# Graph network with five GRU steps: idle transposes in the prologue, another order of the prologue, and another plan of side work by step

## The diff under test

Besides the 78 and 36 transposes of the identity, which nothing reads, the change moves weight loads and their transposes in the prologue, moves the low halves of the fused weights and the later adds of chunk 0 on VectorE, gives the pieces of L0 and of the two normalizations other windows, takes the low half of a state at the head of the next step instead of at the end of a step, changes what the later adjacency transposes and the entering transposes wait for, and places the large buffers ahead of the small ones.

```diff
@@ -78,13 +78,13 @@
 
 class Plan:
 
-    ADJ, Y, HA, HB, SA, SB, OA, OB, GATHER, BACK, REST = 2, 3, 4, 5, 6, 7, 8, 9, 10, 12, (13, 14)
-    DEGREES, SCALED, SPREAD = 11, 13, 14
-    ONES = {5: 0, 6: 1, 7: 2, 8: 3}
-    STATS1 = {14: 0, 15: 1, 16: 2, 17: 3}
-    APPLY1 = {15: [(0, 0)], 16: [(0, 1), (1, 0)], 17: [(1, 1), (2, 0)], 18: [(2, 1)], 19: [(3, 0)], 0: [(3, 1)]}
-    STATS2 = {4: 0, 6: 1, 8: 2, 10: 3}
-    APPLY2 = {7: [(0, 0), (0, 1)], 10: [(1, 0), (1, 1)], 11: [(2, 0)], 12: [(2, 1)], 13: [(3, 0)], 14: [(3, 1)]}
+    ADJ, Y, HA, HB, SA, SB, OA, OB, GATHER, BACK, REST = 2, 3, 4, 5, 6, 7, 7, 8, 9, 10, (12, 13)
+    DEGREES, SCALED, SPREAD = 8, 9, 10
+    ONES = {2: 0, 5: 1, 11: 2, 13: 3}
+    STATS1 = {11: 0, 14: 1, 15: 2, 16: 3}
+    APPLY1 = {12: [(0, 0)], 13: [(0, 1)], 15: [(1, 0)], 16: [(1, 1), (2, 0)], 17: [(2, 1), (3, 0)], 18: [(3, 1)]}
+    STATS2 = {3: 0, 4: 1, 6: 2, 7: 3}
+    APPLY2 = {4: [(0, 0)], 5: [(0, 1)], 6: [(1, 0)], 7: [(1, 1)], 9: [(2, 0), (2, 1)], 10: [(3, 0)], 11: [(3, 1)]}
 
 
 HALVES = (range(SB // 2), range(SB // 2, SB))
...
@@ -197,10 +196,10 @@
         P = [ctx.enter_context(nc.psum_tensor(f"p{i}", [128, 512], f32)) for i in range(8)]
         PR, PH, PZ, PI, PT, PG, PL, PM = P
 
-        WF_BANKS = (1, 0, 5, 4, 7)
-
-        ALONE = dict(adj=(P[4], P[5]), y=(P[6], P[7]), ha=(P[0], P[2]), hb=(P[4], P[5]), s=(P[6], P[7], P[0]),
-                     o=(P[2], P[4]), f=P[3])
+        WF_BANKS = (1, 0, 5, 7, 2)
+
+        ALONE = dict(adj=(P[4], P[5]), y=(P[6], P[7]), ha=(P[0], P[3]), hb=(P[4], P[5]), s=(P[6], P[7], P[0]),
+                     o=(P[3], P[4]), f=P[3])
         SHARED = dict(adj=(PL, PM), y=(PL, PM), ha=(PL, PM), hb=(PL, PM), s=(PL, PM, PL), o=(PM, PL), f=PM)
 
         def banks(c):
@@ -216,7 +215,7 @@
         ac_in = [sem(f"ac{c}_in") for c in range(CHUNKS)]
         ac_act_in = sem("ac_act_in")
         ac_pool_in = [sem(f"ac{c}_pool_in") for c in range(2)]
-        wlt_ok = sem("wlt_ok")
+        wit_ok, wlt_ok = sem("wit_ok"), sem("wlt_ok")
         ident_ok, ac_zero, dve_c, pool_c, exp_ok = map(sem, ("ident_ok", "ac_zero", "dve_c", "pool_c", "exp_ok"))
         prep_t, prep_a, prep_f, prep_hi, prep_lo, fw_ok, b_ok = map(sem, (
             "prep_t", "prep_a", "prep_f", "prep_hi", "prep_lo", "fw_ok", "b_ok"))
@@ -281,9 +280,9 @@
             load_adj_rows(sp, 0, SP_ADJ, ac_in[0])
             load_x_rows(sp, 0, XT_SP, xt_in)
             sp.dma_start(w2[:], W2.rearrange("g (c h) d -> h g c d", c=HC)).then_inc(w2_in, 16)
-            load_chunk(sp, 0)
             sp.wait_ge(ac_zero, 2)
             load_adj_rows(sp, 1, TB, ac_in[1])
+            load_chunk(sp, 0)
             sp.wait_ge(y_ps, 2)
             load_x_rows(sp, 1, range(NT), xt_in)
             for c in range(1, CHUNKS):
@@ -330,6 +329,7 @@
             nc.gpsimd.memset(fused[:], 0.0)
             link(nc.gpsimd.memset(minus_half[:], -0.5))
             load_x_rows(pool, 0, XT_POOL, xt_pool_in)
+            pool.dma_start(maskr[:], nodemask).then_inc(mask_in, 16)
 
             def power(c):
 
@@ -412,15 +412,14 @@
 
             power(0)
             spread(0)
-            pool.dma_start(maskr[:], nodemask).then_inc(mask_in, 16)
             pool.wait_ge(ac_zero, 2)
             load_adj_rows(pool, 1, TA, ac_pool_in[1])
             ones(0)
+            power(1)
             ones(1)
-            power(1)
+            deviation1(0)
             ones(2)
             ones(3)
-            deviation1(0)
             deviation1(1)
             for visit in (2, 3):
                 deviation1(visit)
@@ -452,14 +451,14 @@
             act.wait_ge(ac_zero, 1)
             load_adj_rows(act, 0, ACT_ADJ, ac_act_in)
             act.dma_start(fw[:], fusion_w.partition_broadcast(128)).then_inc(fw_in, 16)
-            act.dma_start(wir, w_ih.rearrange("(c e) d -> e c d", c=3)).then_inc(gates_in, 16)
-            act.dma_start(whr, w_hh.rearrange("(c e) d -> e c d", c=3)).then_inc(gates_in, 16)
-            act.dma_start(wl, weight.rearrange("l c e -> c l e")).then_inc(wl_in, 16)
-            act.dma_start(w1[:], W1.rearrange("g d h -> d g h")).then_inc(w1_in, 16)
             for r0, src in ((0, b1.rearrange("g (c h) -> (g c) h", c=HC)), (NG * HC, b2),
                             (NG * HC + NG, b_ih.rearrange("(c h) -> c h", h=128)),
                             (NG * HC + NG + 3, b_hh.rearrange("(c h) -> c h", h=128))):
                 act.dma_start(rows[r0:r0 + src.shape[0], :], src).then_inc(w_in, 16)
+            act.dma_start(wir, w_ih.rearrange("(c e) d -> e c d", c=3)).then_inc(gates_in, 16)
+            act.dma_start(whr, w_hh.rearrange("(c e) d -> e c d", c=3)).then_inc(gates_in, 16)
+            act.dma_start(w1[:], W1.rearrange("g d h -> d g h")).then_inc(w1_in, 16)
+            act.dma_start(wl, weight.rearrange("l c e -> c l e")).then_inc(wl_in, 16)
 
             def high_weights(l):
 
@@ -540,29 +539,26 @@
             act.wait_ge(fw_ok, 1)
             nc.scalar.activation(fw[:], fw[:], ACT.Exp, bias=fmx[:], accum_out=fsum[:]).then_inc(exp_ok, 1)
             nc.scalar.activation(fmx[:], fmx[:], ACT.Sigmoid)
+            adjacency(0)
             act.wait_ge(prep_t, 1)
-            nc.scalar.copy(wit, P[0][:, 0:GATES])
+            nc.scalar.copy(biasc[:], P[3][:, 128:128 + NG * HC + NG + 6])
+            nc.scalar.copy(maskc[:], P[3][:, 256:256 + B]).then_inc(prep_a, 1)
+            neighbours(0)
             act.wait_ge(prep_t, 2)
+            nc.scalar.copy(wit, P[0][:, 0:GATES]).then_inc(wit_ok, 1)
+            act.wait_ge(prep_t, 3)
             nc.scalar.copy(wh[:, 0, :], P[1][:, 0:GATES]).then_inc(prep_hi, 1)
-            adjacency(0)
-            act.wait_ge(prep_t, 3)
-            nc.scalar.copy(wlt[:, 0:4, :], P[2][:].rearrange("p (l d) -> p l d", l=4))
-            act.wait_ge(prep_t, 4)
-            nc.scalar.copy(wlt[:, 4, :], P[3][:, 0:128]).then_inc(wlt_ok, 1)
-            act.wait_ge(prep_t, 5)
-            nc.scalar.copy(biasc[:], P[3][:, 128:128 + NG * HC + NG + 6]).then_inc(prep_a, 1)
-            neighbours(0)
             act.wait_ge(prep_a, 1)
             hidden_a(0)
+            act.wait_ge(prep_t, 4)
+            nc.scalar.copy(wlt[:, 0:4, :], P[2][:].rearrange("p (l d) -> p l d", l=4))
+            nc.scalar.copy(wlt[:, 4, :], P[1][:, GATES:512]).then_inc(wlt_ok, 1)
             hidden_b1(0)
             second_a(0)
-            act.wait_ge(prep_t, 6)
-            nc.scalar.copy(maskc[:], P[3][:, 256:256 + B]).then_inc(prep_a, 1)
-            high_weights(0)
             act.wait_ge(b_ok, 1)
             output_a(0)
             output_b(0)
-            for l in range(1, LAYERS):
+            for l in range(LAYERS):
                 high_weights(l)
 
             def high_state(visit, bank):
@@ -826,32 +822,31 @@
             nc.vector.tensor_reduce(fmx[:], fw[:], AX.X, ALU.max, negate=True).then_inc(fw_ok, 1)
             scaled(0)
             adjacency(0)
-            dve.wait_ge(prep_hi, 1)
-            TT(wh[:, 1, :], P[1][:, 0:GATES], wh[:, 0, :], ALU.subtract).then_inc(prep_lo, 1)
             dve.wait_ge(exp_ok, 1)
             link(nc.vector.reciprocal(fsum[:], fsum[:]))
             link(TS(fw[:], fw[:], fsum[:], None, ALU.mult))
-            neighbours(0)
             dve.wait_ge(prep_a, 1)
             TT(gb[:], biasc[:, BI:BI + 2], biasc[:, BI + 3:BI + 5], ALU.add)
             TT(fb2[:], biasc[:, NG * HC:BI], fw[:], ALU.mult).then_inc(b_ok, 1)
+            neighbours(0)
+            dve.wait_ge(prep_hi, 1)
+            TT(wh[:, 1, :], P[1][:, 0:GATES], wh[:, 0, :], ALU.subtract).then_inc(prep_lo, 1)
             hidden_b0(0)
             second_b1(0)
             second_b2(0)
             degrees(1)
             gather(0)
-            low_weights(0)
             add(0, True)
             norm1(0)
-            low_weights(1)
-            add(0, False)
+            for l in (2, 1, 0, 4):
+                low_weights(l)
             half_norm1(0, HALVES[1])
-            low_weights(2)
+            add(0, False, range(2))
+            lo_state(0, PL)
+            add(0, False, range(2, PACK))
+            lo_neighbours(0, PG)
             norm1(1)
-            low_weights(4)
-            lo_state(0, PL)
             low_weights(3)
-            lo_neighbours(0, PG)
             norm1(2)
             norm1(3)
             scaled(1)
@@ -883,8 +878,8 @@
                     norm2(stats2(w))
                 if w.sg + 2 < CHUNKS and w.i == Plan.DEGREES:
                     degrees(w.sg + 2)
-                if w.sg + 2 < CHUNKS and w.i == Plan.SCALED:
-                    scaled(w.sg + 2)
+                if k and ALL_WINDOWS[k - 1].turn == "step":
+                    lo_state(k + 2)
                 dve.wait_ge(r_ok, k + 1)
                 STT(cg[:, p, :], PH[:], bhn, rg[:, p, :], ALU.add, ALU.mult).then_inc(t1_ok, 1)
                 dve.wait_ge(i_ps, k + 1)
@@ -898,8 +893,8 @@
                     lo_state(k + 2, PL if k < 2 else None)
                 if w.feed:
```

(86 more changed lines are left out.)

## The program it belongs to

```python
# x (64,128,128), adj (64,128,128) float32; GROUPS: 5 lists of nodes below 25
# L0: for each group g, two graph convolutions on the group's nodes
norm_adj = dinv[:, :, None] * (adj_g + I) * dinv[:, None, :]
h     = relu(norm_adj @ (x_g @ W1[g]) + b1[g])
out_g = relu(norm_adj @ (h @ W2[g]) + b2[g])
fused[:, idx] += softmax(fusion_w)[g] * out_g
x = layernorm(x + fused)
# L1: gated graph network, 5 layers
A = (adj != 0)
h = x
for l in range(5):
    m   = h @ weight[l]
    agg = einsum('bij,bid->bjd', A, m)
    gi, gh = agg @ w_ih.T + b_ih, h @ w_hh.T + b_hh
    r, z = sigmoid(i_r + h_r), sigmoid(i_z + h_z)
    n = tanh(i_n + r * h_n)
    h = (1 - z) * n + z * h
x = layernorm(x + h * mask)
```

## Where the time went without the edit

| what | value |
|---|---|
| time, median of 3 | 565.17 us |
| time of the profiled execution | 564.52 us |
| its span in the profile | 562.6 us |
| PE busy | 519.8 us (92%) |
| PEld busy (weight load, overlaps PE) | 434.3 us (77%) |
| DVE busy | 447.4 us (80%) |
| ACT busy | 371.0 us (66%) |
| POOL busy | 259.5 us (46%) |
| share of PE in the chain that ended last | 68% |
| share of DVE in it | 16% |

### One profiled run, no edit

One profiled execution on the slowest core, in us unless ns is written; L12 is line 12 of the kernel. 1 busy time (PEld: TensorE's weight loads), 2 busy tenths in 40 slices (PEclk: granted clock), 3 DMA queues, 4 the chain that ended last, 5 costly groups with the idle time before them and its releaser, 6 DMA issues.

```text
span 562.6 us, 8366 instructions
## 1 busy us (share of the span) xinstructions
PE 519.8 (92%) x2907; PEld 434.3 (77%) x2907; DVE 447.4 (80%) x970; ACT 371.0 (66%) x682; POOL 259.5 (46%) x304
## 2 busy tenths in 40 slices
PE   1969899999999999999999999999999999999980
PEld 1747788888778789887778788888878888888860
DVE  4268766779998877779998877779998899887785
ACT  2336665676586665777787666678787666788644
POOL 7275422673463225666373323566264324442335
PEclk9987999999999999999999999999999999999995
DMA  5839610000000000001000000000100000001002
GB/s 130 210 94 241 156 33 5 1 1 0 2 1 1 1 27 5 20 2 37 20 1 1 1 0 2 9 12 20 38 0 2 1 1 1 19 20 34 5 0 75
DMA packets 35664, 17.27 MB, mean 31 GB/s; under 512 B 4429, under 2 KB 35584, under 8 KB 35624
## 3 DMA queue, kind: packets, MB, share of 16 engines
q1 hardware_dynamic: 32569, 15.13, 10.3%
q10 hardware_dynamic: 2639, 1.42, 1.0%
q0 software_dynamic: 416, 0.20, 0.2%
HBM read 12.54 MB, written 4.19 MB: 30 GB/s over the span
## 4 chain that ended last, share of the span: by engine, by line
PE 68%; DVE 16%; POOL 6%; ACT 4%; issue 3%; ACTq 2%; DMA 1%; DVEq 0%; POOLq 0%
PE p L1065 14%; PE p L1067 14%; PE p L1066 14%; PE p L1059 9%; PE p L1052 6%; PE p L970 3%; DVE hT L802 2%; DVE cg L889 2%; DVE cg L892 2%; DVE xn L757 2%; DVE dg L800 2%; PE p L944 2%; PE p L963 1%; DMA rows<-in_L_gnn_b_hh_dram 1%; POOL dg L435 1%
## 5 line engine op out<-in xcount | busy, mean ns | idle before, releaser
L435 POOL TENSOR_TENSOR dg<-hT,ng 128x512 f32<-128x512 f32 x80 | 125.3, 1566 | 264.5 <-ACT ng L626 264.5
L1065 PE MATMUL p<-hhi,wh 128*128 128x512 f32 x240 | 102.9, 429 | 1.6 <-DVE cg L889 1.0
L889 DVE SCALAR_TENSOR_TENSOR cg<-p,biasc,rg 128x512 f32<-128x512 f32 x80 | 59.6, 744 | 55.1 <-ACT rg L613 54.8
L1065 PE MATMUL p<-ghi,wf 128*128 128x512 f32 x240 | 101.7, 424 | 0.0
L1066 PE MATMUL p<-hlo,wh 128*128 128x512 f32 x240 | 95.1, 396 | 0.0
L1067 PE MATMUL p<-hhi,wh 128*128 128x512 f32 x240 | 95.0, 396 | 0.0
L1067 PE MATMUL p<-ghi,wf 128*128 128x512 f32 x240 | 94.9, 395 | 0.0
L1066 PE MATMUL p<-glo,wf 128*128 128x512 f32 x240 | 94.9, 395 | 0.0
L788 DVE TENSOR_TENSOR hlo<-hT,hhi 128x512 fp32r<-128x512 f32 x76 | 75.8, 998 | 3.8 <-ACT hhi L637 0.6
L613 ACT ACTIVATE rg<-p,gb 128x512 f32<-128x512 f32 x80 | 55.3, 691 | 33.0 <-PE p L1067 27.0
L626 ACT ACTIVATE ng<-cg,biasc 128x512 f32<-128x512 f32 x80 | 57.9, 724 | 27.9 <-DVE cg L892 27.5
(11 more groups left out here) (129 smaller groups left out, 837.7 us busy)
## 6 DMA issues: line engine op xcount, KB each, us to landing
xn<-in_x_dram SPq DMA_DIRECT2D x8, 512.0 KB, 5.2
an<-in_adj_dram SPq DMA_DIRECT2D x8, 512.0 KB, 7.3
out_dram<-xn SPq DMA_DIRECT2D x16, 256.0 KB, 2.3
xt<-in_x_dram SPq DMA_DIRECT2D x16, 50.0 KB
w<-in_L_gnn_W_dram ACTq DMA_DIRECT2D x1, 640.0 KB, 8.8
w<-in_L_gnn_W_dram SPq DMA_DIRECT2D x1, 640.0 KB, 8.0
zg<-in_L_gnn_weight_dram ACTq DMA_DIRECT2D x1, 320.0 KB, 6.7
xt<-in_x_dram SPq DMA_DIRECT2D x8, 36.0 KB
```

What stands on the lines that cost most here:

```text
L435: nc.gpsimd.tensor_tensor(dg[:, w.k % 2, :], hT[:, w.slot, :], ng[:, w.k % 2, :], ALU.subtract).then_inc(d_ok, 1)
L889: STT(cg[:, p, :], PH[:], bhn, rg[:, p, :], ALU.add, ALU.mult).then_inc(t1_ok, 1)
L1065: MM(bank[:], w[:, 0, cols], xhi, start=start, stop=False)
```

## Expected

The prediction took TensorE as the limit from about 50 to 545 us, after a prologue chain of TensorE and VectorE. From 565.2 us it took 3.5 (steps) and 1.5 (prologue), giving 560.2; it said 560.5, range 556.5 to 564.3.

## Timing with the edit

Faster: a run takes 1.5% less time than it did.

The changed kernel takes 556.02 us (median of 4 runs, 555.02 to 558.70); the kernel before took 565.11 us beside it (564.72 to 565.83). The ratio is 0.9845, with a 95% interval of 0.9806 to 0.9885: 1.2 to 1.9% faster. The profiled execution took 555.05 us, with a span of 553.0 us (before 564.52 and 562.6).

A forecast was written before the change was run, and what follows sets the result against it.

The forecast's parts named there:

- Only idle time can be won: From about 50 to 545 us: TensorE is the limit, no product is added; about 3.5 us net to go.
- 8.6 us of its marked waits: TensorE's idle time in the steps: 5.0 us behind hT, 3.6 us in adjacency transposes; half expected to go, 3.5 net.
- Adjacency waits: Three waits behind the low half, 3.6 us; later ones wait for the high half instead, the first (1.64 us) stays.
- Prologue, 1.5 us won: Before the steps: net gain of 1.5 us from idle transposes and earlier bias rows, against a new normalization wait.
- The 78 and 36 idle transposes: Prologue: 78 shrink products from 17.81 to 24.2 us by about 3 us; 36 shorten first transposes and aggregation about 1.5.
- The bias rows: Prologue: TensorE stops for them until 17.59 us; asked for sooner, they give back about 1 us.
- The wait for visit 1's normalization: Prologue: visit 1's transposes, which met no wait at 49.17 us, wait about 3 to 4 us for ScalarE.
- The strongest way to the other side: 78 transposes stay at 0.22 us, visit 1 waits 4 us, hT late more often: about 568 us; slower given 0.10.

## Looking back

### Why the prediction was wrong

The prediction forecast 560.5 us, faster, with a range of 556.5 to 564.3; the kernel takes 556.0, against 565.1 before. The direction was right, and the gain of 9.1 us was near twice the 4.7 forecast.

**The main cause of the gain** lies in the 80 steps: 11.0 us between the first gate activation and the last (493.96 us before, 482.93 after). In the kernel before, VectorE and not TensorE limited several steps of each chunk, waits on the low half of the state held others, and the places of the buffers slowed every product a little. (A chunk is 20 steps, and L0 is the graph convolution that runs beside them for the next chunk.)

- 4.9 us: VectorE's work, spread by the new table of windows and moved away from GpSimd's subtractions. With the old table, and with the low half (the state less its high half, a subtraction on VectorE) back at the end of its step, the steps take 4.9 us more; with the old table alone 1.3, with the low half's old place alone 2.7. VectorE was busy 95% of three consecutive steps that took 19.17 us before; they now take 16.45, and with both put back 19.69, again at 95%. The 4.9 us are what is left of 10.5 us won in steps 11 to 17 of the chunks: steps 7 to 10 lose 6.1 us, 4.1 of them in a new wait for GpSimd's grouped sums.
- 3.8 us: the steps with the adjacency transposes, in each of three chunks (1.3, 1.2 and 1.2 us). In the later two they wait for the high half now. With the old waits (and the old places of the buffers) these two steps lost 1.24 and 1.25 us again. In the first chunk the low half is still waited for, and the gain comes from the prologue: the step took 8.51 us before and 7.03 to 7.19 us in the six kernels with the changed order of the prologue, whatever else was put back, but 9.57 us with VectorE's older order. The traces suggest why, though it was not tried by itself: TensorE came to the wait 1.8 us later, while GpSimd, which is behind with its own prologue work there, started the first step's subtraction 1.05 us earlier (57.27 and not 58.32 us), and the state's sum after it took 0.69 and not 1.67 us.
- 2.8 us over all the other steps: in the last chunk a step takes 5.47 us and not 5.53, and a product of a low half 390 ns and not 395. With the large buffers back behind the small ones it is 5.53 us and 395 ns again, and these steps lose 3.2 us in sum.

The sum is 11.5; 0.4 us are given back in step 1.

**"Only idle time can be won" in the steps: this is the step that failed.** The forecast held TensorE to be the limit from 50 to 545 us, took the 8.6 us of its marked waits as all that there was to win, and 3.5 us as the gain. (Even of the 8.6 us, 2.3 us was one wait that ended at 548 us, behind the last step's gate.) Marked idle time fell about as forecast: from 60 to 530 us it was 7.8 us and is 4.8. But the gain was 11.0 us, and the term that was mis-sized is this one: 3.5 us forecast, 11.0 measured. A product is drawn 0.39 us long and the next starts after 0.23 us, so every short stop hides 0.16 us, and a step limited by VectorE at 5.96 us showed PE busy for 5.76 us where 5.47 us suffice. The time per step would have shown it: 5.5 us where TensorE alone limits, and 5.7 to 7.0 us in steps 13 to 17 of the first two chunks with the same 31 matrix instructions. The places of the buffers were put at nothing in the forecast, and that term was 2.8 us.

**Adjacency waits.** Three waits of the adjacency transposes on the low half, 3.6 us in sum, were expected to go but for the first one of 1.64 us. The second and third went, and gave 1.23 us each where 0.99 was marked. The first did not stay either: 0.35 us of it is left.

**Prologue, 1.5 us won.** This term failed too. Up to the first gate activation 1.4 us were lost in the profiled execution, and 3.0 to 3.2 us in the profiles of four kernels that share the prologue. With step 1, which grew by 0.4 us, and step 2, which won 1.3 us by it, the prologue's net in the profiled execution is 0.5 us lost. The single terms were:

- The 78 and 36 idle transposes were to save about 3 us in the products behind 17.8 us and 1.5 us in the first transposes and aggregation of a visit. The second came nearly true for visit 0 (0.63 and 1.06 us, where they took 1.09 and 1.92). But in the wait of 4.28 us behind it the granted clock fell to 0.50, and visit 1's transposes (1.09 us, 0.60 before) and the nine products behind them gave 1.5 us back; the forecast had this wait but not that it would cost the clock. The first came to 1.3 us in the changed kernel (its 18 neighbour products and the 20 products behind them took 6.94 us, 8.23 before) and to nothing in the five others with idle transposes (8.13 to 8.55 us). Together the idle transposes save 1.2 to 3.0 us: without them the first gate comes at 54.94 us, with them at 51.92 to 53.75. The 78 run 10.3 to 11.3 us, start slow and become fast, but then TensorE stops several times, last for 1.3 to 2.2 us until x has come, and in five of the six profiles with idle transposes the first eight products behind that wait took 2.03 us, half speed, as before.
- The bias rows are no longer waited for, but the transfer of x is, to 16.99 us where the neighbour products started at 17.81: 0.8 us won, 1 forecast.
- The wait for visit 1's normalization: 3 to 4 us forecast, 4.28 measured. But it costs less than it looks. With the adds and visit 1's statistics put back ahead on VectorE the wait is gone and the first gate comes at 49.85 us, yet the kernel takes 555.86 us, the same as the changed one: step 2 grows from 7.18 to 9.57 us, since GpSimd's work for visits 2 and 3 then holds the first subtraction and with it the state.

**The strongest way to the other side** was that the idle transposes stay slow and that the state hT comes late more often. Neither happened: the 78 took 10.3 us, and no wait for hT on VectorE is left between 52 and 533 us. What did come instead is 4.1 us of waiting for GpSimd's grouped sums. With the table of windows alone put back this wait is gone, but steps 11 to 17 take 7.3 us more.

### What to carry to other kernels

Where a kernel repeats a step, compare the time per step with that of the steps in which only the limiting engine counts. The difference is the loss, and the idle time marked beside pipelined matmuls is only a part of it. Look for another engine that is over 90% busy in just those steps, and spread its work; ask also whether a wait protects what the instruction really reads, since a wait that is loose in one schedule is tight in another. A wait in a prologue is worth removing only if the next chain behind it is shorter: here the wait of 4.28 us went and the kernel took the same time.

### What the runs showed of the hardware

- VectorE's subtraction with both inputs in SBUF stops while GpSimd's subtraction is under way. GpSimd's ran from 186.57 to 188.20 us, and VectorE's, started at 186.98, ended at 188.75, 0.55 us behind it; with no GpSimd subtraction beside it it takes 0.67 us (at 151.43 us of the changed kernel). The Trainium skill ("SBUF — State Buffer", section "Who interferes with whom") says that a VectorE instruction with two SBUF inputs contends with a GpSimd instruction that reads SBUF, that the lock is exclusive and that the order of issue decides who blocks; this trace agrees. The low half reads hT and the high half from SBUF, and its mean was 998 ns before and 876 after, 1045 with its old place in the new table, and 801 with its new place in the old table.
- A product of 512 columns with a low half takes 390 or 395 ns in the last chunk, and the only difference there is where the buffers lie (steps of 5.47 and 5.53 us). Which of the buffers does it, and why, stays open: it was not tried.
- The granted clock in the records read 1.00 from 1.75 to 3.00 us of the changed kernel, where 6 transposes of 128 columns took 1.25 us (0.21 each, the pace of 1.2 GHz), and as well from 7 to 12 us, where 47 took 5.00 us (0.11 each, that of 2.4 GHz). Early in this prologue the durations show the pace and the clock column does not. The same prologue came out up to 1.8 us different from kernel to kernel (first gate at 51.92 to 53.75 us), as the eight neighbour products behind the wait for x took 1.14 or 2.03 us.
- The Trainium skill ("TensorE: Matmul & The Clock Gate", section "Part 1: The HAM clock gate") says that the number of slow products at the start differs between runs of one kernel; the same 78 transposes took 10.31 to 11.26 us in the profiles of six kernels, which agrees.
